# Second attention's output formed transposed with probabilities normalised first, in a two-layer gated cross-attention and mixture-of-experts kernel

### What does this kernel compute?

```python
xn = _layernorm(x, ln_g, ln_b)
q = xn @ Wq
kv = media @ Wkv
k, v = jnp.split(kv, 2, axis=-1)
q, k, v = (split_heads(q) * scale, split_heads(k), split_heads(v))
sim = jnp.einsum('bhid,bhjd->bhij', q, k)
sim = jnp.where(media_mask[:, None, None, :], sim, neg_inf)
attn = jax.nn.softmax(sim, axis=-1)
out = jnp.einsum('bhij,bhjd->bhid', attn, v)
out = out.transpose(0, 2, 1, 3).reshape(x.shape[0], x.shape[1], INNER)
return out @ Wo
```

### Which lines change?

- v1 has no column of ones any more. pv writes the output transposed: v is the stationary operand (128x64), the transposed probabilities are the moving one (128 columns), and the two heads of a pair go to partitions 0 to 63 and 64 to 127 of one bank. The transposes o1T and the pieces rs1 and o1 are gone; o1Tc copies pv's bank.
- The exponentials p0 and p1 accumulate their row sums (accum_out) into sm1. VectorE takes the reciprocals (rs1_0, rs1_1, kept in PSUM) and multiplies the probabilities with them in place (pn0, pn1), before the transposes pT0 and pT1.
- The first sample's statistics (st_a) stand first on VectorE, its first context tile second in the DMA queue, and x's third chunk is loaded after the second qkvc.
- With this all lags, the order of the pieces within each engine's step, the PSUM banks and with them many waits are new.

```diff
-        v1 = sb("v1", [P, V_HELD, H1, D1 + 1])
+        v1 = sb("v1", [P, V_HELD, H1 * D1])
...
-        rs1 = sb("rs1", [P, 2, 4])
-        o1 = sb("o1", [P, H1, D1])
+        sm1 = sb("sm1", [P, H1])
...
+        rs1_0, rs1_1 = psV[:, 320:324], psV[:, 324:328]
...
@@ sync engine
             load_x(0)
-            step(0)
+            load_ctx(0)
             sp.dma_start(gates[:, 0:2], a["g_xattn"].partition_broadcast(P)).then_inc(d_gate, 16)
             sp.dma_start(gates[:, 2:4], a["g_ffn"].partition_broadcast(P)).then_inc(d_gate, 16)
+            load_x(1)
+            load_ctx(1)
...
-            load_x(1)
-            step(1)
             sp.dma_start(wu0[:, :], a["wu0T"]).then_inc(d_wu0, 16)
+            load_ctx(2)
...
+            for k in range(3, CTX):
+                load_ctx(k)
+            sp.dma_start(b1s[:, :, :], a["b1T"].rearrange("e p c -> p e c")).then_inc(d_b1, 16)
+            done(sp, "qkvc", 1)
             load_x(2)
@@ scalar engine (p1 likewise)
                 if live(t, "p0"):
...
                         last = nc.scalar.activation(p1[:, 0, c, :], PB["s1_0"][:, c * P:(c + 1) * P], ACT.Exp,
-                                                    bias=nmx1[:, k % 2, 0 + c:1 + c])
+                                                    bias=nmx1[:, k % 2, 0 + c:1 + c], accum_out=sm1[:, 0 + c:1 + c])
@@ scalar engine
                 if live(t, "o1Tc"):
                     k = t - LAG["o1Tc"]
-                    done(act, "o1T", k)
-                    nc.scalar.copy(o1T[:, :, :], quarters(PB["o1T"])).then_inc(S["o1Tc"], 1)
+                    done(act, "pv", k)
+                    nc.scalar.copy(o1T[:, :, :], quarters(PB["pv"])).then_inc(S["o1Tc"], 1)
@@ tensor engine
-                if live(t, "o1T"):
-                    k = t - LAG["o1T"]
-                    done(pe, "o1", k)
-                    for c in range(4):
-                        last = nc.tensor.transpose(PB["o1T"][:, c * P:(c + 1) * P], o1[:, 2 * c:2 * c + 2, :], ident[:, :])
-                    last.then_inc(S["o1T"], 1)
...
                 if live(t, "pv"):
...
-                            last = mm(PB[f"pv_{n}"][:, c * (D1 + 1):(c + 1) * (D1 + 1)], pT[:, n, c, :], v1[:, k % V_HELD, 2 * c + n, :], start=True,
-                                      stop=True)
+                            r = slice(n * D1, (n + 1) * D1)
+                            h = 2 * c + n
+                            last = mm(PB["pv"][r, c * P:(c + 1) * P], v1[:, k % V_HELD, h * D1:(h + 1) * D1], pT[:, n, c, :], start=True, stop=True,
+                                      skip_group_check=True)
@@ vector engine
-                if live(t, "rs1"):
-                    k = t - LAG["rs1"]
-                    done(dve, "pv", k)
-                    nc.vector.reciprocal(rs1[:, :, :], pv_banks()[:, :, :, D1]).then_inc(S["rs1"], 1)
-                if live(t, "o1"):
-                    k = t - LAG["o1"]
-                    done(dve, "rs1", k)
-                    tt(o1[:, :, :].rearrange("p (c n) d -> p n c d", n=2), pv_banks()[:, :, :, 0:D1], bc(rs1[:, :, :], 3, D1), ALU.mult).then_inc(S["o1"], 1)
...
+                if live(t, "rs1_0"):
+                    k = t - LAG["rs1_0"]
+                    done(dve, "p0", k)
+                    nc.vector.reciprocal(rs1_0[:, :], sm1[:, 0:4]).then_inc(S["rs1_0"], 1)
+                if live(t, "pn0"):
+                    k = t - LAG["pn0"]
+                    done(dve, "rs1_0", k)
+                    tt(p1[:, 0, :, :], p1[:, 0, :, :], bc(rs1_0[:, :], 2, P), ALU.mult).then_inc(S["pn0"], 1)
```

More of the change, by code:

```diff
@@ L415, in step @@
                     k = t - LAG["av3"]
+                    done(pool, "e0", k)
                     d = slice(6, 8)
@@ new lines, in step @@
+                if live(t, "p0"):
+                    k = t - LAG["p0"]
+                    done(act, "nmx", k)
+                    for c in range(4):
+                        last = nc.scalar.activation(p1[:, 0, c, :], PB["s1_0"][:, c * P:(c + 1) * P], ACT.Exp,
+                                                    bias=nmx1[:, k % 2, 0 + c:1 + c], accum_out=sm1[:, 0 + c:1 + c])
+                    last.then_inc(S["p0"], 1)
+                if live(t, "p1"):
+                    k = t - LAG["p1"]
+                    for c in range(4):
+                        last = nc.scalar.activation(p1[:, 1, c, :], PB["s1_1"][:, c * P:(c + 1) * P], ACT.Exp,
+                                                    bias=nmx1[:, k % 2, 4 + c:5 + c], accum_out=sm1[:, 4 + c:5 + c])
+                    last.then_inc(S["p1"], 1)
@@ L893, in step @@
                     done(pe, "x3", k + 1)
+                    if k >= 31:
+                        done(pe, "e2h3c", k - 27)
                     biased(PB["router"][:, 0:E], "br", xnT[:, (k + 6) % 2, 2, :], wr[:, :]).then_inc(S["router"], 1)
+                if live(t, "su_norm"):
+                    done(pe, "su_sq", 0)
+                    mm(PB["norm"][0:PROJ, 0:NG - NR], ones32[:, :], simsq[:, :], start=True, stop=True).then_inc(S["su_norm"], 1)
+                if live(t, "c1t"):
+                    k = t - LAG["c1t"]
+                    done(pe, "c1f", k - 2)
+                    for c in range(4):
+                        y = flat(yT[:, 8 + 2 * k + c // 2, :, :])
+                        last = nc.tensor.transpose(PB["c1t"][k % 2][0:HALF, c * P:(c + 1) * P], y[:, (c % 2) * HALF:(c % 2 + 1) * HALF], ident[:, :])
+                    last.then_inc(S["c0t"], 1)
@@ new lines, in step @@
+                if live(t, "pos"):
+                    k = t - LAG["pos"]
+                    done(pe, "chosen", k)
+                    if k == 0:
+                        pe.wait_ge(d_h, 16)
+                    if k <= 26:
+                        done(pe, "x1", k + 5)
+                    if k >= 28:
+                        done(pe, "e2h2c", k - 26)
+                    mm(PB["pos"][:, 0:E], before[:, :], chosen[:, k % 2, :], start=True, stop=True).then_inc(S["pos"], 1)
+                if live(t, "v"):
+                    k = t - LAG["v"]
+                    done(pe, "p0", k - 1)
+                    mm(PB["v"][:, :], ctx[:, k % CTX, :], wkv1[:, H1 * D1:], start=True, stop=True).then_inc(S["v"], 1)
@@ new lines, in step @@
+                if live(t, "su_proj"):
+                    done(pe, "su_sim", 0)
+                    mm(PB["proj"][:, 0:NG], wp0[:, :], sim19[:, :], start=True, stop=True)
+                    mm(PB["proj"][:, NG:2 * NG], bpwide[:, :], sim19[:, :], start=True, stop=True).then_inc(S["su_proj"], 1)
+                if live(t, "pT0"):
+                    k = t - LAG["pT0"]
+                    done(pe, "pn0", k)
+                    for c in range(4):
+                        last = nc.tensor.transpose(PB["pT0"][:, c * P:(c + 1) * P], p1[:, 0, c, :], ident[:, :])
+                    last.then_inc(S["pT0"], 1)
@@ new lines, in step @@
+                if live(t, "c3m"):
+                    k = t - LAG["c3m"]
+                    done(pe, "c3ys", k)
+                    done(pe, "c2f", k + 2)
+                    done(pe, "c3f", k - 2)
+                    for c in range(4):
+                        last = mm(PB["c3m"][k % 2][:, (c // 2) * P:(c // 2 + 1) * P], combT[:, 2 * (12 + k) + c // 2, c % 2, :], ys[:, k % 2, c, :],
+                                  start=(c % 2 == 0), stop=(c % 2 == 1))
+                    last.then_inc(S["c0m"], 1)
@@ new lines, in step @@
+                if live(t, "c3t"):
+                    k = t - LAG["c3t"]
+                    if k == 0:
+                        done(pe, "e3yc", 7)
+                    done(pe, "c3ys", k - 2)
+                    for c in range(4):
+                        y = flat(yT[:, 8 + 2 * k + c // 2, :, :])
+                        last = nc.tensor.transpose(PB["c3t"][k % 2][0:HALF, c * P:(c + 1) * P], y[:, (c % 2) * HALF:(c % 2 + 1) * HALF], ident[:, :])
+                    last.then_inc(S["c0t"], 1)
@@ L959, in step @@
                     last.then_inc(S["c0m"], 1)
-                if live(t, "pv"):
-                    k = t - LAG["pv"]
-                    done(pe, "pT1c", k)
-                    for n in range(2):
-                        for c in range(4):
-                            last = mm(PB[f"pv_{n}"][:, c * (D1 + 1):(c + 1) * (D1 + 1)], pT[:, n, c, :], v1[:, k % V_HELD, 2 * c + n, :], start=True,
-                                      stop=True)
-                    last.then_inc(S["pv"], 1)
+                if live(t, "kT"):
+                    k = t - LAG["kT"]
+                    if k == 0:
+                        pe.wait_ge(d_b, 16)
+                    if k == 27:
+                        done(pe, "c0ys", k - 27)
+                    for c in range(4):
+                        last = mm(PB["kT"][:, c * P:(c + 1) * P], wkv1[:, c * P:(c + 1) * P], ctx[:, k % CTX, :], start=True, stop=True)
@@ new lines, in step @@
+                if live(t, "e3y"):
+                    k = t - LAG["e3y"]
+                    done(pe, "e3h1c", k)
```

(199 more changed lines are left out.)

1113 lines of the change are left out of this document (472 added, 641 removed), and 34 rows, old and new, of tables (BANK, LAG, SIGNALS).

### What does the profiler show before the change?

The page is one execution under the profiler, slowest core; times in us unless marked ns, Lnnn a source line. Parts: engine busy times, 40 slices in busy tenths (PEclk is TensorE's granted clock), DMA queues, the critical chain, the costliest instruction groups (busy, mean ns, idle before and its releaser), DMA issues.

```text
span 542.3 us, 11339 instructions
## 1 busy us (share of the span) xinstructions
PE 487.9 (90%) x3878; PEld 420.3 (78%) x3878; DVE 425.5 (78%) x1310; ACT 392.0 (72%) x1226; POOL 358.1 (66%) x450
## 2 busy tenths in 40 slices
PE   0236899999999999999999999999999999988986
PEld 0123577778787888899888888899989889888985
DVE  4598789999999999988889899988898864451213
ACT  1123578888888888888888888988888887654542
POOL 3256688899889998888888888888888552110000
PEclk9999999999999999999999999999999999999999
DMA  7400000000000111011111111011111111036532
GB/s 191 139 1 1 7 9 7 6 7 7 6 5 7 45 45 46 6 45 46 45 45 46 44 45 45 2 45 45 47 45 40 42 40 50 10 104 189 178 94 79
DMA packets 37337, 25.78 MB, mean 48 GB/s; under 512 B 3584, under 2 KB 32928, under 8 KB 37152
## 3 DMA queue, kind: packets, MB, share of 16 engines
q1 hardware_dynamic: 36416, 23.19, 15.1%
q10 hardware_dynamic: 864, 1.87, 1.0%
HBM read 22.95 MB, written 2.10 MB: 46 GB/s over the span
## 4 chain that ended last, share of the span: by engine, by line
PE 79%; DVE 9%; DMA 5%; ACT 3%; issue 1%; POOL 1%; SPq 1%; DVEq 0%; ACTq 0%; POOLq 0%
PE psum L965 10%; PE psum L789 7%; PE psum L1033 6%; PE psum L888 5%; PE psum L934 5%; PE psum L849 5%; PE psum L1021 3%; PE psum L927 3%; PE psum L913 2%; PE psum L767 2%; PE psum L1027 2%; DMA w2s<-in_W 2%; PE psum L977 2%; PE psum L808 2%; PE psum L727 2%; DVE o L1076 2%
## 5 line engine op out<-in xcount | busy, mean ns | idle before, releaser
L469 POOL TENSOR_TENSOR prod_qk<-qkv 128x1024 f32<-128x1024 f32 x32 | 66.1, 2065 | 13.5 <-ACT qkv L599 13.5
L965 PEld LDWEIGHTS psum<-v,pT 128*128 128x128 f32 x512 | 60.0, 192 | 10.2 <-ACT pT L673 10.2
L965 PE MATMUL psum<-v,pT 128*128 128x65 f32 x512 | 62.0, 274 | 0.1
L490 POOL TENSOR_TENSOR prod_qk<-qkv 128x1024 f32<-128x1024 f32 x29 | 60.4, 2083 | 0.0
L1165 DVE TENSOR_REDUCE nmx<-psum 128x8 f32<-128x1024 f32 x32 | 39.1, 1221 | 7.0 <-PE psum L793 6.8
L789 PEld LDWEIGHTS psum<-kT,qT 64*128 64x128 f32 x512 | 31.3, 188 | 12.7 <-ACT qT L580 12.0
L411 POOL TENSOR_TENSOR rstd<-var,minus_half 128x4 f32<-128x4 f32 x38 | 38.7, 1019 | 3.0
L1259 DVE TENSOR_REDUCE psum<-prod_qk 128x128 f32<-128x1024 f32 x32 | 39.0, 1220 | 0.6 <-POOL prod_qk L490 0.3
L645 ACT ACTIVATE p<-psum,nmx 128x128 f32<-128x128 f32 x128 | 36.6, 369 | 4.0 <-DVE nmx L1165 2.2
L1094 DVE TENSOR_REDUCE o<-prod_av 128x64 f32<-128x1024 f32 x32 | 38.7, 1209 | 0.4 <-POOL prod_av L437 0.4
L1264 DVE TENSOR_REDUCE psum<-prod_qk 128x128 f32<-128x1024 f32 x32 | 39.0, 1218 | 0.0
(11 more groups left out here) (244 smaller groups left out, 1588.9 us busy)
## 6 DMA issues: line engine op xcount, KB each, us to landing
w1s<-in_W SPq DMA_DIRECT2D x32, 256.0 KB, 2.7
w2s<-in_W SPq DMA_DIRECT2D x32, 256.0 KB, 3.2
ctx_ring<-in_ctxT SPq DMA_DIRECT2D x32, 64.0 KB, 2.9
out<-o_out SPq DMA_DIRECT2D x16, 128.0 KB, 1.8
x_all<-in_x SPq DMA_DIRECT2D x4, 448.0 KB, 6.0
pack_b<-in_pack_b ACTq DMA_DIRECT2D x1, 1025.0 KB, 5.8
pack_a<-in_pack_a ACTq DMA_DIRECT2D x1, 279.5 KB, 2.9
bufT<-in_biases ACTq DMA_DIRECT2D x1, 192.0 KB, 4.9
```

The costliest lines, as they stand in the source:

```text
L469: nc.gpsimd.tensor_tensor(pqk, qv, kv, ALU.mult).then_inc(S["qka"], 1)
L490: nc.gpsimd.tensor_tensor(pqk, qv, kv, ALU.mult).then_inc(S["qkb"], 1)
L965: last = mm(PB[f"pv_{n}"][:, c * (D1 + 1):(c + 1) * (D1 + 1)], pT[:, n, c, :], v1[:, k % V_HELD, 2 * c + n, :], start=True, stop=True)
```

### How fast was the old version?

| what | value |
|---|---|
| median of 3 runs | 541.86 us |
| profiled execution, its own time | 544.04 us |
| its span | 542.3 us |
| TensorE (matmul) busy | 487.9 us, 90% |
| VectorE busy | 425.5 us, 78% |
| ScalarE busy | 392.0 us, 72% |
| GpSimd busy | 358.1 us, 66% |
| chain that ended last | TensorE 79%, VectorE 9%, DMA 5%, ScalarE 3% |
| an accumulator read of ScalarE | 0.19 us busy, the next instruction starts 0.09 to 0.10 us after it |
| starts of the score product of successive samples | 62.73, 75.06, 87.27 ... 199.27, 211.75, 224.51, 238.22, 251.94 ... 440.83, 453.94, 465.95 |

### What did the forecast say?

Start bound by waits, steady stage by engines: VectorE for the first 12 samples, TensorE for the later 19. Terms -7 (start) + 5 (first stage) - 5 (later stage) - 1 (tail) = -8, giving 534 us, range 522 to 548.

### Did it help?

New time over old: 0.970, so faster.

The kernel after took 524.85 us, the median of 4 runs (522.95 to 528.86), beside 541.24 us (539.0 to 544.82) for the kernel before: ratio 0.970, 95% interval 0.965 to 0.975. That is twice the gain that was forecast. The profiled execution took 525.24 us, its span is 523.4 us.

The account below looks back on a forecast made before the run.

Parts of the forecast that it names:

- The start: Pipeline start: VectorE's first attention product moves from 21.12 to about 13 us, and most of that lasts: -7 us.
- over 85% busy from there on: VectorE after its first attention product: so busy that most of the earlier start lasts to the end, -7 us.
- The stage without experts: First 12 samples, about 62 to 212 us: VectorE sets the pace and gains 0.65 us a sample, +5 us.
- The pace of the expert stage: Later 19 samples: TensorE falls to 12.7 us, VectorE limits at 12.9, 13.15 with waits; 19 x -0.25 = -5 us.
- The tail: End of the kernel: it loses the transposes of the output too, -1 us.
- The forecast's strongest way to a slower kernel: Column halves don't overlap, VectorE's chain costs 0.6 us on 31 samples: 554 us; slower by over 1% given 0.17.

Follow-up runs that it names:

- both costs: Kernel after, with output products ordered by column half and the four transposes of the probabilities' second half done twice: 538.23 us, ratio 0.992 to the kernel before.

### Why was the forecast right in its direction and its gain half of the measured one?

**The main cause.** The times of progress here are starts of the second attention's row maximum, an operation that occurs once a sample. The kernel gained 18.9 us by the spans of the two profiled executions (16.4 by the medians: the profiled execution before was 2.8 us slower than its median, and which row holds that is not known). TensorE, which bound the kernel from the 14th sample on, has about 1.2 us less to do for each sample: the four transposes of the output (0.44) and 0.7 to 0.8 of the output product, 1.90 to 1.09 us. Part of that shortens the sample, from 13.4 to 13.7 us down to 13.04, VectorE's new pace. Beneath this pace TensorE has time left, and the new lags put work of the third expert group and of the first combination into it that stood behind the last sample before. Three runs show it. With 0.93 us a sample of TensorE's work put back (the output products by column half, four transposes done twice) and nothing else changed, the span went from 523.4 to 535.8 us, and all 12.4 us of that came before the last row maximum. With the third and fourth experts and the combination put two steps later it went to 528.0, and there it was the time behind the last row maximum that grew, from 65.09 to 70.76. And with the old order of the first loads it went to 532.9. No run joins the first two, so how they add up isn't shown. VectorE's extra work took 5.5 us back in the stage without experts.

**The start (forecast: -7 us, that stays to the end).** Right, within 1 us. VectorE's first attention product moved from 21.12 to 13.01 us, the first row maximum of the second attention came 6.0 us earlier and the second 6.5. With the old order of loads alone the product moved back to 22.27 and the end by 9.5 us, with the marks of all samples in between shifted by 9.3 to 9.6: nothing downstream caught up. The 9.5 are more than the 6 gained, because the first context tile let TensorE start at 19.78 us there and at 17.21 before. The premise "over 85% busy from there on" was a little off: from 60 to 80 us VectorE was busy for 16.16 of 20 us before.

**The stage without experts (forecast: VectorE +0.65 us a sample, +5 in all).** Right in its result: 12.48 to 13.02 us a sample, +5.5 over the 12 samples from the second row maximum to the 14th. The parts were not quite those forecast. Busy rows of one VectorE group in the kernel before (126 to 188 us) and of the same group after (128 to 193 us):

```profile
L1080 DVE CAST idxf<-idx 128x2 f32<-128x2 uint32 x5 | 2.6, 511 | 0.0
```

```profile
L1191 DVE CAST idxf<-idx 128x2 f32<-128x2 uint32 x5 | 4.4, 882 | 0.0
```

This conversion of two columns, which the change doesn't touch, costs 0.37 us more at its new place. Together VectorE has 12.86 us of work a sample where it had 11.95 (39.52 and 38.31 of 40 us between 120 and 160), +0.9 and not +0.65; but it had been idle for 0.5 us a sample before and is for under 0.2 now. Two errors of the forecast offset each other here, so the exact size is luck.

**The pace of the expert stage (forecast: TensorE down to 12.7, VectorE at 12.9 the new limit, 13.15 with waits).** The mechanism is right, and shown; the 12.7 is partly luck. The old output product was read as 1.73 us from a row that holds 14 of its 16 products; all 16 take 1.90. And from the forecast's own terms, 13.4 less 0.5 for the transposes and 0.5 for the product, comes 12.4 and not 12.7. Measured is 12.68, with somewhat more expert work in the samples than before; what the rest of the difference is made of was not tried. The new product depends on the order in which the column halves (64 of the array's output columns each, one head of a pair in each) are served: 1.09 us for the 16 products when they alternate, 1.58 us when they are taken half by half. That they run at once is the reading that fits; whether the products or their weight loads overlap is not separated. By the Trainium skill, page "TensorE: Matmul & The Clock Gate", section "Part 3: Packing small matmuls — row/col tiling", products with few output rows that lie in distinct column groups run concurrently; the two orders bear that out, at 1.45 times rather than twice. With the scaling passes cut to 8 columns TensorE is busy for 159.99 of 160 us and a sample takes 12.68 us: that is TensorE's own need, 0.36 us below VectorE's 13.04. Four extra transposes, 0.44 us a sample, left the sample at 13.05 us and cost 2.8 us in all, counted from the first row maximum, in place of the 8 that a kernel bound by TensorE would pay.

**The tail (forecast: -1 us, the transposes that fall away there).** This is the step that failed. The tail is all that comes after the last row maximum. It took 74.93 us before and 65.09 after, -9.8 us. I priced the expert stage by the slower engine per sample, took the difference to the old pace, and left the tail as it was but for 1 us. But the tail is not a fixed piece: it is the work that the lags leave behind the last sample. It took 64.6 to 65.8 us in every variant that kept the new lags, whether TensorE had more to do (64.84 with 0.93 us a sample put back) or VectorE less (64.60 with the scaling passes cut), and 70.76 with the experts and the combination two steps later. In the new lags the products of the third expert group behind the last row maximum fell from 124 to 100 and those of the first combination from 16 to none. Such work has to be done beneath the samples instead, and there the saving comes in: of about 1.2 us saved on each sample only some 0.4 showed as a shorter sample, and the moved work fills part of the rest. Putting those 24 expert products back behind the last sample, by lags, lengthened the tail by 5.7 us and shortened the time before by only 1.1. The forecast had the lags of both kernels before it and didn't compare them. What is left of the 9.8, about 4 us, are the last sample's own shorter matmuls (about 1.2 us: the output product, and the four transposes that are gone), the first combination's 16 products (estimated at 16 x 0.112 = 1.8) and less idle time; these were read from the two traces and not tried alone.

**The last three samples** (-2.6 us) belonged, in the forecast, to the 19 samples of the expert stage (-5 us). There VectorE has less to do, and samples took 12.60, 12.05 and 10.98 us where 13.06, 13.10 and 12.02 stood before; with TensorE's 0.93 us put back they took 37.78 us together in place of 35.63, so most of this gain is TensorE's too. Stage and last samples together gave -8.1 where -5 was forecast.

**The forecast's strongest way to a slower kernel** (the halves don't overlap and VectorE's cost lands on every sample, 554 us) needed the first condition, which the order of the products decides: even taken half by half they cost 0.5 us more and the kernel stayed at 534.37 us, below the 541.74 of the kernel before on that chip.

What stays open: how much of the 1.2 us a sample is worth without the new lags, that is, in the schedule of before, and what the new lags are worth with the old output product. Neither was tried.

### What carries over to other kernels?

Where a pipeline of samples is followed by a tail of the same engine's work, price a saving on that engine by its total to the end, and then ask which of it the tail's work can move into; the pace per sample shows only what another engine lets through. Compare the schedule's lags as well as the operations: 24 expert products cost 1.1 us beneath another engine's pace here and 5.7 us in the tail. When half-width matmuls go to two column halves, alternate them.

### What did the runs show of the hardware that I had not expected?

**A small VectorE operation that lasts as long as a GpSimd one.** The conversion of 128x2 elements takes 0.16 us at its shortest and 0.87 to 0.89 in the steady stage. Timeline of the kernel after, 125.2 to 128.9 us:

```profile
125.77 1.11 POOL L421 TENSOR_TENSOR prod_av<-e,qkv 128x512 f32<-128x512 f32 x1
...
126.03 0.88 DVE L1191 CAST idxf<-idx 128x2 f32<-128x2 uint32 x1
...
126.83 1.11 POOL L428 TENSOR_TENSOR prod_av<-e,qkv 128x512 f32<-128x512 f32 x1
```

It begins while a GpSimd product runs and ends at 126.91, 0.03 us after that product's end at 126.88. So it is in all of the first 27 samples of this kernel: the conversion begins during such a product and ends 0.02 or 0.03 us after it; in the last five, where no such product runs, it takes 0.16 or 0.17. In the kernel before it is the same, at 133.83 for 0.51 us, with the GpSimd product ending at 134.32. Without most of the scaling passes, where it falls elsewhere, it took 0.16 to 0.19 us in all 32 samples. The mask's 32x128 conversion, 0.22 us before, took 1.97 us at its new place beside a GpSimd product of 2.03. The Trainium skill, page "SBUF — State Buffer", section "SBUF: two separate sides", says that VectorE and GpSimd share a pair of SBUF ports under an exclusive lock held for the whole instruction, for VectorE operations in a two-port mode or with two SBUF inputs, and that the loser blocks. The cases here agree with that for the conversion, which ended with the GpSimd product each time; no run was made to isolate it. The scaling passes, with an operand in SBUF and one in PSUM, showed nothing of the kind: 0.69 us each, whatever GpSimd did.

**TensorE's clock in the fill.** In the kernel after the granted clock stood at half, the lower of the two levels (1.2 GHz), from about 25 to 48 us, and was below full in places up to 56; in the kernel before it was full there. Busy time and clock of the kernel after (PE busy is the third number, the clock stands before the last two):

```profile
20.00:24.00 4.00, 2.50 (x11) 1.94 (x10) 3.76 (x9) 1.02 (x2) 2.31 (x3) 1.00 0.21 56
...
28.00:32.00 4.00, 1.32 (x5) 0.23 (x3) 3.97 (x6) 0.81 (x3) 1.31 (x2) 0.50 0.41 97
...
40.00:44.00 4.00, 1.34 (x4) 0.25 (x2) 3.99 (x9) 1.29 (x5) 2.88 (x4) 0.50 0.01 2
```

Before it fell, TensorE was busy for 5.03 of the first 20 us, for 2.50 of the 4 us shown first and for 1.61 of the next 4, in which it fell. Little came of it, as VectorE was full for most of that time: in the run with four transposes doubled the clock stayed full throughout and the first row maximum was at 56.74 us, 1.5 us earlier than in the kernel after; in the three other variants whose clock fell as it did here (column halves, both costs, later lags) it was at 58.05 to 58.28 us.

**An accumulator read is cheap.** The eight exponentials of a sample start 0.34 us apart with a read of the row sum between them, and 0.25 us apart before: 0.7 us of ScalarE a sample. VectorE, which set the pace, never waited for ScalarE between 120 and 400 us.
